# Step lists for all engines, an overlapped expert loop, new pooling and convolution steps, and fewer, larger spreading DMAs

## Chip, cores and metric

The program runs on the 8 cores of one Trainium2 chip. Each core takes 4 of the 32 images, as two pairs of images (p = 0 and 1), and no core waits for another. The metric is the device time of the slowest core in microseconds (us). PE is TensorE, DVE is VectorE, ACT is ScalarE, POOL is GpSimd, and SP is SyncE, which issues all DMAs.

## What is computed

Two blocks on x of shape (32, 64, 56, 56), each added to its input. The first one is attention against pooled keys, the second a mixture of 8 experts on every pixel, of which 2 are chosen:

```python
q = adaptive_avg_pool2d(ln(x), 16, 16); q = q + dwconv3x3(q, qconv_w, qconv_b)
q = layernorm(q) @ qw.T
for i, ps in enumerate([11, 8, 6, 4]):
    p = adaptive_avg_pool2d(ln(x), ps, ps); p = p + dwconv3x3(p, dconv_w[i], dconv_b[i])
k, v = layernorm(concat(pools)) @ kvw.T          # 237 keys, 8 heads of 8
o = (softmax(q k^T * SCALE) v) @ projw.T + projb
x = x + resize_bilinear(o, 56, 56)
t = ln(tokens(x)); rw, re = top_k(softmax(t @ router_w.T), 2)
x = x + t + sum_e combine[:, e] * (gelu(t @ w1[e] + b1[e]) @ w2[e] + b2[e])
```

## The kernel before

An image pair lies in SBUF as 128 rows (2 images of 64 channels) of 3136 pixels, cut into CHUNKS = 7 chunks of 448 pixels per pair, 14 in all. The order of the work in the first stage is written out by hand: ORDER_PE, ORDER_ACT, ORDER_DVE and ORDER_POOL are lists of steps, which `stage1_pe` and its like (lines 430, 620, 820, 923) turn into instructions. The engines run their own lists and meet by semaphores.

First stage, for each chunk: "center" (L442) makes the tokens with PE, "sq" (ACT, L629), "ssq" (DVE, L829), "stat" (ACT, L634 and L638) and "xn" (DVE, L837) normalise them, and "normalize" (L470) is the pooling on PE against the table `poolm`. Then for each pair: "evac" (ACT, L652 to L661) brings the five pooled grids to SBUF, "conv" (DVE, L785 and L788) makes the 3x3 convolution of the three larger grids and "conv_small" (POOL, L804 to L817) that of the two smaller ones; "gcen" (L480), "gvar" (L485), "gn" (L870) are the layer norm; "proj", "sel", "qk" make queries and keys. Attention goes by halves (p, b, n) with n = 0 to 7: "score" (PE, L406), "max" (DVE, L883), after 8 of them "shift" (PE, L566) and "add" (DVE, L890), then "exps" (PE, L413), "prob" (ACT, L708), and "pv" (PE, L578). "osum", "den", "recip" and "onorm" divide by the sums, "oproj" (L593) is the output projection, needed before the expert loop begins. "warm" and "warm_late" (L453, L449) are 20 idle steps of PE.

Second stage: `stage2_pe`, `stage2_act`, `stage2_dve` and `stage2_pool` are called once for each chunk k. A call does the experts of chunk k (8 units u: two matmuls at L1020, gelu on ACT at L1124, multiplication with the shares on DVE at L1183, called `weigh`, and the second layer at L1040), and, for later chunks, the share rows of k + 1 (`shares_to_rows` L973, `shares_out` L1082), the routing of k + 2 (`centre2` L962, `square2` L1072, ssq L1222, `norm_scale` L1269 on POOL, tokens scaled L1239, `high_part` L1090, `low_part` L1276 on POOL, `back_to_channels` L999, `tokens_out` L1104) and the resized attention of k + 3 (`resize_chunk` L987, L1162). PE's order in a call is fixed, with the last `second_layer(3)` at its end. Only 4 buffers hold weighed units (`hidc[:, u % 4, :]`), and 4 PSUM banks hold the units (P_Z). Two PSUM banks, P_FA and P_FB, are used in turn by `centre2` and by `back_to_channels`.

`spread_shares` on SP stores the 16 rows of shares to DRAM (L1416), waits until they have landed, and then issues 8 DMAs of 224 KB (L1428), each from DRAM to 64 partitions and 2 of the 8 units. The finished chunk goes out at L1441, and SP waits for it in its own order.

Of the kernel before, what the change touches and what calls it, by code (L numbers as in the profile page):

```python
# [88 lines left out]
M_ONE, M_EPS6, M_EPS5, M_RANK, M_NEGHALF = 0, 1, 2, 10, 18  # L89
M_WIDE = 26  # L90
# [1411 lines left out]
```

## Time and profile before

| | us |
|---|---|
| time, median of 3 runs (325.77 to 327.68) | 326.38 |
| time of the profiled execution | 324.93 |
| its span, slowest core | 322.7 |
| spans of the 8 cores | 317.1 to 322.7 |
| busy PE, DVE, ACT, POOL | 270.4, 216.0, 163.1, 109.9 |

The span runs from the first to the last instruction of the slowest core. The difference of 2.2 us to the time of the same execution lies around it. Busy time of PE overlaps with itself, since matmuls are pipelined: two starts tell more than one duration. Each fp32 matmul of the program is two instructions in the trace.

### The profile page before, as it was taken

The page shows a single profiled execution, that of the slowest core. Times are in us where ns is not written, and L with a number is a line of the kernel's source. Part 1 is how long each engine was busy: PE and PEld are TensorE (multiplying, and loading weights), DVE is VectorE, ACT ScalarE, POOL GpSimd, SP SyncE. Part 2 cuts the span into 40 slices and gives each one's busy share as a digit, 9 for nine tenths or more (in the row PEclk, how much of TensorE's full clock was granted, in tenths as well). Part 3 has the DMA queues.
Part 4 walks back from the last instruction along what each step waited for, and adds up shares of the span by engine and source line. Part 5 has one row for each costly group of instructions (what it writes and reads, how often), then busy time and mean ns, then how long its engine had stood idle before and what let it go on. Part 6 is the DMA issues. An engine that isn't in the chain of part 4 may idle for free.

```text
span 322.7 us, 4681 instructions; the slowest of 8 cores (317.1 to 322.7 us)
## 1 busy us (share of the span) xinstructions
PE 270.4 (84%) x1440; PEld 178.7 (55%) x1440; DVE 216.0 (67%) x499; ACT 163.1 (51%) x364; POOL 109.9 (34%) x230
## 2 busy tenths in 40 slices
PE   5499958357776886869999998999999999998896
PEld 5499937244343744558556465455555554664442
DVE  0355974988246434684887978878878878788453
ACT  1345334114652237356585575575665765755642
POOL 5004961500011002564354354444353442544200
PEclk9879978555957566766999999999999999999999
DMA  7997000000000000037769669469488487595691
GB/s 172 285 323 242 6 1 0 0 0 2 0 0 2 0 1 2 0 58 180 156 154 210 139 159 223 116 151 233 96 192 187 123 211 161 121 234 122 149 237 47
DMA packets 23641, 37.87 MB, mean 117 GB/s; under 512 B 3568, under 2 KB 22864, under 8 KB 23376
## 3 DMA queue, kind: packets, MB, share of 16 engines
q1 hardware_dynamic: 23616, 37.56, 49.0%
q8 instruction: 12, 0.20, 0.3%
q14 instruction: 13, 0.11, 0.1%
HBM read 33.94 MB, written 3.61 MB: 116 GB/s over the span
## 4 chain that ended last, share of the span: by engine, by line
PE 40%; DVE 25%; ACT 12%; issue 9%; POOL 7%; DMA 5%; SPq 1%; DVEq 0%; POOLq 0%; ACTq 0%
DVE prob L1183 9%; PE ps L1040 6%; PE ps L1020 4%; PE ps L470 4%; PE ps L962 4%; DVE pick L1209 4%; PE ps L578 4%; DMA xp<-in_x 3%; PE ps L406 3%; ACT prob L708 3%; PE ps L442 2%; PE ps L593 2%; ACT ps L1124 2%; PE ps L973 2%; ACT shares L1083 2%
## 5 line engine op out<-in xcount | busy, mean ns | idle before, releaser
L1124 ACT ACTIVATE ps<-ps,b 128x448 f32<-128x448 f32 x112 | 63.2, 605 | 26.8 <-PE ps L1020 26.7
L1040 PE MATMUL ps<-prob,w 128*64 128x448 f32 x224 | 65.2, 565 | 9.1 <-DVE prob L1183 9.1
L1020 PE MATMUL ps<-us,w1h 128*128 128x448 f32 x112 | 47.0, 420 | 0.0
L1183 DVE TENSOR_TENSOR prob<-ps,early 128x448 f32<-128x448 f32 x56 | 32.7, 617 | 14.6 <-ACT ps L1124 11.5
L1020 PE MATMUL ps<-us,w1l 128*128 128x448 f32 x112 | 41.5, 371 | 0.0
L1183 DVE TENSOR_TENSOR prob<-ps,prob 128x448 f32<-128x448 f32 x56 | 32.6, 617 | 11.9 <-ACT ps L1124 8.9
L1020 PEld LDWEIGHTS ps<-us,w1h 128*128 128x128 f32 x112 | 21.3, 190 | 29.8 <-issue 19.7
L708 ACT ACTIVATE prob<-ps 119x512 f32<-119x512 f32 (+1 forms) x32 | 17.7, 594 | 33.3 <-PE ps L413 33.2
L1040 PEld LDWEIGHTS ps<-prob,w 128*64 128x64 f32 x224 | 16.3, 134 | 31.7 <-DVE prob L1183 23.3
L1276 POOL TENSOR_TENSOR uts<-sq,uts 112x512 fp32r<-112x512 f32 x14 | 17.8, 1269 | 28.4 <-ACT uts L1090 28.4
L406 PE MATMUL ps<-qk 32*128 32x238 f32 x64 | 16.0, 459 | 13.5 <-DVE negmax L883 9.3
L883 DVE TENSOR_REDUCE negmax<-ps 128x2 f32<-128x474 f32 x32 | 19.4, 646 | 7.4 <-PE ps L406 7.2
L1269 POOL TENSOR_TENSOR rstd<-varr,misc 112x8 f32<-112x8 f32 x14 | 23.1, 1648 | 1.1
L1020 PEld LDWEIGHTS ps<-us,w1l 128*128 128x128 f32 x112 | 21.4, 191 | 1.0
L406 PEld LDWEIGHTS ps<-qk 32*128 32x128 f32 x64 | 11.2, 291 | 19.2 <-issue 16.5
L829 DVE TENSOR_REDUCE ssq<-sq 112x8 f32<-112x512 f32 x14 | 9.3, 680 | 18.4 <-ACT sq L629 18.4
L442 PE MATMUL ps<-center,xp 128*112 128x128 f32 x112 | 16.8, 307 | 4.4 <-DMA xp<-in_x 4.3
L413 PE MATMUL ps<-qk 32*119 32x256 f32 (+1 forms) x64 | 13.8, 432 | 6.5 <-ACT prob L708 6.5
L1097 ACT ACTIVATE top<-top 112x8 f32<-112x8 f32 x13 | 2.7, 209 | 32.7 <-POOL top L1284 32.7
L470 PE MATMUL ps<-poolm,xn 112*128 112x168 f32 x112 | 19.2, 330 | 0.0
L470 PEld LDWEIGHTS ps<-poolm,xn 112*128 112x128 f32 x112 | 18.5, 212 | 1.0 <-issue 1.0
L442 PEld LDWEIGHTS ps<-center,xp 128*112 128x112 f32 x112 | 15.5, 206 | 5.0 <-DMA xp<-in_x 4.9
(129 smaller groups left out, 499.2 us busy)
## 6 DMA issues: line engine op xcount, KB each, us to landing
early<-rows SPq DMA_DIRECT2D x56, 224.0 KB, 5.7
prob<-rows SPq DMA_DIRECT2D x56, 224.0 KB, 5.5
xp<-in_x SPq DMA_DIRECT2D x14, 224.0 KB, 8.9
out_x<-xp SPq DMA_DIRECT2D x14, 224.0 KB, 3.9
prob<-in_k_resize SPq DMA_DIRECT2D x1, 1792.0 KB, 12.5
poolm<-in_k_pool SPq DMA_DIRECT2D x1, 1286.2 KB, 10.8
rows<-exact SPq DMA_DIRECT2D x14, 28.0 KB, 1.8
prob<-in_wq SPq DMA_DIRECT2D x1, 256.0 KB, 6.8
```

Source lines behind the costliest of these rows:

```text
L406: return nc.tensor.matmul(bank(P_S + n % 2, 128, NKE, 256 * g), qk[r, p, b, g, 128 * qt:128 * qt + 128], qk[r, p, b, g, NQ:NTE], start=Tru ...
L413: return nc.tensor.matmul(bank(P_E + n % 2, KEYS[kt], NQ, NQ * g), qk[r, p, b, g, at:at + KEYS[kt]], qk[r, p, b, g, 0:NQ], start=True, sto ...
L442: i = pe.matmul(bank(P_TOK[n % DEEP], TILE, 128, 128 * j), xp[:, p, at:at + TILE], center[:, 0:128], start=True, stop=True)
L470: i = pe.matmul(place.rearrange("p (a r) -> p a r", a=2)[:, :, 0:G1], xn[:, (CHUNKS * p + k) % DEEP, 128 * j:128 * j + 128], poolm[:, loc: ...
L708: act.activation(prob[0:n, b, u, a, :, :].rearrange("p g q -> p (g q)"), bank(P_E + a, n, 2 * NQ), ACT.Exp, scale=SCALE).then_inc(prob_rea ...
L883: dve.tensor_reduce(negmax[:, b, qt, :, row:row + 1], src, AX_X, ALU.max, negate=True).then_inc(max_ready, 1)
L1020: i = pe.matmul(bank(P_Z[u % 4], 128, CHUNK), w[:, 128 * e:128 * e + 128], us[:, (CHUNKS * p + k) % RING, b, :], start=(w is w1h), stop=(w ...
L1040: pe.matmul(ps[C * b:C * b + C, P_Y, 0:CHUNK], w2[:, e, :], hidc[:, u % 4, :], start=False, stop=(e == EPAIRS - 1), skip_group_check=True) ...
L1124: act.activation(z, z, ACT.Gelu, bias=b1[:, e:e + 1]).then_inc(hid_ready, 1)
L1183: dve.tensor_tensor(hidc[:, u % 4, :], bank(P_Z[u % 4], 128, CHUNK), weights[chunk % 2][:, u, :], ALU.mult).then_inc(hidc_ready, 1)
L1269: pool.tensor_tensor(rstd2[:, :], varr[:, :], misc[0:TILE, M_NEGHALF:M_NEGHALF + G], ALU.pow).then_inc(rstd2_ready, 1)
L1276: pool.tensor_tensor(uts[:, :, :, C:2 * C].rearrange("p j b c -> p (j b) c"), ut[:, :, :, :].rearrange("p j b c -> p (j b) c"), uts[:, :, ...
```

## The change

- All engines run step lists to the end. The tables hold the first stage and the entry to the expert loop (up to part of chunk 3), and BODY_PE, BODY_ACT, BODY_DVE, BODY_POOL and BODY_SP are repeated for c = 2 to 16 with chunk numbers counted from c. The stage2 functions are gone; their parts ("first", "open", "second", "gelu", "weigh", "y", "top" and so on) are steps. Routing and resize work is one step of the pipeline earlier, and `hidc` holds 8 units. The attention of pair 1 and the first chunks' routing are interleaved, and the experts of chunk 0 start before "oproj" of pair 1.
- The sums of pair 1 are inverted by way of DRAM (four small DMA steps, "invert" on DVE).
- Pooling: the table has only the columns that a tile of 2 image rows touches (28 to 52 for each half, 44 mostly, in place of 84) and holds the means. `poolm` has 2320 columns in place of 2940, and is loaded after the seven chunks of pair 0. "evac" has 8 instructions in place of 16.
- Convolution: the 16x16 grid goes by products on ACT ("plane") and sums on POOL ("plane_sum"); for pair 0 the small grids are products on ACT and one reduction on DVE; DVE keeps the 11x11 and 8x8 grids.
- The shift of a half is 2 transposes in place of 4. The copy of `resize` (3584 columns) is POOL's in place of DVE's. The idle steps of PE are gone. P_E has 3 banks for pair 1.
- A chunk's shares are stored with 2 DMAs and spread with 4 DMAs of 448 KB, each onto 64 partitions and 4 units.

```diff
-    ("warm", 0, 0), ("center", 0, 0), ("center", 0, 1), ("warm", 0, 1), ("warm", 0, 2), ("center", 0, 2),
...
+    ("center", 0, 0), ("center", 0, 1), ("center", 0, 2), ("center", 0, 3), ("center", 0, 4), ("center", 0, 5),
...
+HIDC = 8
...
-        hidc = prob_half[:, 4 * CHUNK:8 * CHUNK].rearrange("p (u n) -> p u n", u=4)
+        hidc = prob_half[:, 0:HIDC * CHUNK].rearrange("p (u n) -> p u n", u=HIDC)
...
+        def conv_product(p, i, tap, dst):
+            dst = dst.rearrange("p (h w) -> p h w", w=POOLS[i])
+            return nc.scalar.activation(dst, conv_source(p, i, tap), ACT.Identity if tap == 0 else ACT.Copy,
+                                        **({"bias": convb[:, i:i + 1]} if tap == 0 else {}), scale=convw[:, i, tap:tap + 1])
...
+                elif s[0] == "plane_sum":
+                    tap, turn = s[2], (TAPS - 1) * p + s[2] - 1
+                    after(pool, plane_ready, TAPS * p + tap + 1)
+                    if tap > 1:
+                        after(pool, plane_added, turn)
+                    total = grids[:, p, 0:NQ]
+                    pool.tensor_tensor(total, total, planes[:, turn % 3, :], ALU.add).then_inc(plane_added, 1)
...
+        def repeated(steps):
+            return [(s[0], c + s[1], *s[2:]) for c in range(ENTRY, ALL + 3) for s in steps if c + s[1] < ALL]
...
-            for k in range(3, CHUNKS):
+            for k in range(2, CHUNKS):
                 load(0, k)
+            sp.dma_start(poolm[:, :], t["k_pool"]).then_inc(pool_in, 16)
...
-                for half in range(2):
-                    for b in range(2):
-                        for odd in range(2):
-                            first = EXPERTS * b + 4 * half + odd
-                            sp.dma_start(weights[slot][64 * odd:64 * odd + 64, 4 * half + b:4 * half + b + 3:2, :],
-                                         rows_dram[slot, first:first + 3:2, :].partition_broadcast(64)
-                                         ).then_inc(weights_ready[slot][half], 16)
...
+                for odd in range(2):
+                    sp.dma_start(weights[slot][64 * odd:64 * odd + 64, 4 * half:4 * half + 4, :]
+                                 .rearrange("p u n -> p (u n)"),
+                                 rows_dram[slot, odd, 4 * half * CHUNK:(4 * half + 4) * CHUNK].partition_broadcast(64)
+                                 ).then_inc(weights_ready[slot][half], 16)
```

PE in the expert loop, one chunk of the kernel before (L1020 first layer, L1040 second layer, L962 `centre2`, L973 share rows, L987 resize, L999 back to channels):

```order
L1040 MATMUL ps<-prob,w 64x448 x2
L1020 MATMUL ps<-us,w1h 128x448
L1020 MATMUL ps<-us,w1l 128x448
L1020 MATMUL ps<-us,w1h 128x448
L1020 MATMUL ps<-us,w1l 128x448
L1040 MATMUL ps<-prob,w 64x448 x2
L987 MATMUL ps<-resize,osplit 128x448 x4
L999 MATMUL ps<-eye,uts 128x112 x8
L1040 MATMUL ps<-prob,w 64x448 x2
```

The same engine in the repeated body of the changed kernel (L1251 first layer, L1273 second layer, L1236 back, L1198 `centre2`, L1209 share rows):

```order
L1273 MATMUL ps<-prob,w 64x448 x4
L1251 MATMUL ps<-us,w1h 128x448
L1251 MATMUL ps<-us,w1l 128x448
L1236 MATMUL ps<-eye,uts 128x112 x8
L1251 MATMUL ps<-us,w1h 128x448
L1251 MATMUL ps<-us,w1l 128x448
L1273 MATMUL ps<-prob,w 64x448 x4
L1198 MATMUL ps<-center,xp 112x144 x4
L1209 MATMUL ps<-eye,share 128x112 x4
```

The second layer comes in two groups of four units, with first-layer units of the next chunk ahead of it and between.

PE at the end of the attention of pair 1, before (L578 is "pv", L449 idle steps, L593 "oproj" of pair 1):

```order
L578 MATMUL ps<-prob,val 32x256 x16
L449 MATMUL ps<-eye 128x128 x2
L999 MATMUL ps<-eye,uts 128x112 x8
L962 MATMUL ps<-center,xp 112x144 x4
L449 MATMUL ps<-eye 128x128 x2
L973 MATMUL ps<-eye,share 128x112 x4
L987 MATMUL ps<-resize,osplit 128x448 x2
L593 MATMUL ps<-wp,onorm 128x64 x8
L999 MATMUL ps<-eye,uts 128x112 x8
L1020 MATMUL ps<-us,w1h 128x448
```

And in the changed kernel (L537 is "exp", L703 "pv", L1261 and L1264 open the sum of chunk 0):

```order
L537 MATMUL ps<-qk 118x256 x4
L1224 MATMUL ps<-resize,osplit 128x448 x2
L1261 MATMUL ps<-us,stack 128x448 x2
L1264 MATMUL ps<-shares,b2s 128x448
L537 MATMUL ps<-qk 118x256 x2
L703 MATMUL ps<-prob,val 32x256 x16
L1236 MATMUL ps<-eye,uts 128x112 x8
L1251 MATMUL ps<-us,w1h 128x448
```

The first expert unit follows the last "pv" with one step between; "oproj" of pair 1 stands behind the fifteenth first-layer unit.

SP at the entry to the loop in the changed kernel, where the small DMAs of the sums stand between the stores (L1564) and the spreads (L1578):

```order
L1564 DMA rows<-exact 4x2x448 x2
L1578 DMA early<-rows 64x1792 x2
L1598 DMA sums_rows<-osum 4x1024
L1578 DMA early<-rows 64x1792 x2
L1603 DMA sums<-sums_rows 128x32
L1564 DMA rows<-exact 4x2x448 x2
L1608 DMA parts_rows<-sums 128x32
L1578 DMA prob<-rows 64x1792 x2
L1615 DMA den<-parts_rows 32x1024 x4
L1564 DMA rows<-exact 4x2x448 x2
L1578 DMA prob<-rows 64x1792 x2
```

Before, each store was followed by its 8 spreading DMAs and nothing else but the output of a chunk.

## Rows read from the trace of the kernel before

**Rows 1.** Windows by stage: us, busy (count) per engine, PEclk, DMA share, GB/s

```profile
0.00:30.80 30.80, 22.94 (x147) 22.39 (x147) 11.43 (x18) 10.48 (x29) 8.80 (x18) 0.89 0.91 265
58.80:117.00 58.20, 40.48 (x244) 26.71 (x248) 35.78 (x73) 20.83 (x39) 5.18 (x12) 0.59 0.00 1
117.00:146.40 29.40, 22.30 (x150) 15.54 (x150) 16.09 (x41) 14.56 (x28) 12.94 (x25) 0.67 0.14 28
146.40:191.10 44.70, 42.79 (x204) 27.00 (x203) 33.48 (x83) 28.30 (x59) 18.93 (x41) 0.96 0.76 166
191.10:322.70 131.60, 120.03 (x559) 68.25 (x557) 98.88 (x237) 77.55 (x164) 47.90 (x106) 1.00 0.70 162
```

**Rows 2.** The same view of one chunk's period in the loop

```profile
208.60:221.20 12.60, 11.83 (x60) 7.02 (x58) 10.14 (x26) 7.94 (x17) 5.50 (x12) 1.00 0.75 172
```

**Rows 3.** PE's timeline of one period: start, us, operation, count, [idle before]

```profile
222.21 1.50 PE L1040 MATMUL ps<-prob,w 128*64 128x448 f32 x4 [0.77 <-DVE prob L1183]
223.64 0.47 PE L1020 MATMUL ps<-us,w1h 128*128 128x448 f32 x1
...
224.56 1.14 PE L962 MATMUL ps<-center,xp 128*112 128x144 f32 x8
...
226.95 0.56 PE L1031 MATMUL ps<-us,stack 128*128 128x448 f32 x2
...
227.65 0.97 PE L1040 MATMUL ps<-prob,w 128*64 128x448 f32 x4
228.55 0.47 PE L1020 MATMUL ps<-us,w1h 128*128 128x448 f32 x1
...
232.60 0.67 PE L987 MATMUL ps<-resize,osplit 128*128 128x448 f32 x2
233.11 0.93 PE L999 MATMUL ps<-eye,uts 112*128 112x112 f32 x8
234.82 1.12 PE L1040 MATMUL ps<-prob,w 128*64 128x448 f32 x3 [0.78 <-DVE prob L1183]
```

**Rows 4.** The chain that ended last, in order of time: start, us, what

```profile
3.52 10.65 DMA xp<-in_x
...
30.90 0.76 ACT early L652 x7
...
45.02 2.00 PE ps L480 x2
...
58.76 0.80 PE ps L406 x4
...
133.30 0.60 ACT osum L715
...
141.27 3.68 PE ps L593 x16
...
146.44 1.52 PE ps L1020 x4
...
306.41 5.46 DMA prob<-rows
...
319.53 0.63 DVE xp L1260
```

**Rows 5.** POOL's timeline before its first convolution

```profile
29.24 0.45 POOL L766 TENSOR_TENSOR b2s<-prob,b2s 32x128 fp32r<-32x128 f32 x1
```

**Rows 6.** The timeline of the same period, POOL, DVE and SP

```profile
229.23 5.12 SPq L1428 DMA_DIRECT2D prob<-rows  x8
...
231.34 1.27 POOL L1276 TENSOR_TENSOR uts<-sq,uts 112x512 fp32r<-112x512 f32 x1 [2.27 <-ACT uts L1090]
...
231.57 1.11 DVE L1209 TENSOR_TENSOR pick<-pick,top 112x64 f32<-112x64 f32 x1
...
234.01 0.23 DVE L1209 TENSOR_TENSOR pick<-pick,top 112x64 f32<-112x64 f32 x1
```

**Rows 7.** The window in which one chunk's shares are spread

```profile
229.20:240.00 10.80, 1.00 0.88 179
```

More of the change, by code:

```diff
@@ new lines @@
+    ("score", 1, 1, 0), ("shift", 1, 0), ("oproj", 0), ("score", 1, 1, 1), ("exp", 1, 0, 0), ("score", 1, 1, 2),
+    ("resize", 0), ("score", 1, 1, 3), ("exp", 1, 0, 1), ("score", 1, 1, 4), ("exp", 1, 0, 2), ("score", 1, 1, 5),
+    ("exp", 1, 0, 3), ("score", 1, 1, 6), ("exp", 1, 0, 4), ("score", 1, 1, 7), ("resize", 1), ("centre2", 0),
+    ("shift", 1, 1), ("exp", 1, 0, 5), ("exp", 1, 0, 6), ("exp", 1, 0, 7), ("exp", 1, 1, 0), ("exp", 1, 1, 1),
+    ("exp", 1, 1, 2), ("exp", 1, 1, 3), ("exp", 1, 1, 4), ("pv", 1, 0, 0), ("back", 0), ("pv", 1, 0, 1),
@@ new lines @@
+    ("second", 1, 0), ("first", 1, 5), ("first", 1, 6), ("oproj", 1), ("back", 3), ("resize", 4), ("first", 1, 7),
+    ("second", 1, 1), ("centre2", 4), ("second", 1, 2), ("second", 1, 3), ("first", 2, 0), ("first", 2, 1),
+    ("rows", 3), ("first", 2, 2), ("open", 2), ("first", 2, 3), ("resize", 5), ("first", 2, 4), ("first", 2, 5),
+    ("second", 2, 0), ("first", 2, 6), ("back", 4), ("first", 2, 7), ("second", 2, 1), ("first", 3, 0),
+    ("centre2", 5), ("second", 2, 2), ("second", 2, 3), ("first", 3, 1), ("first", 3, 2), ("rows", 4),
@@ L115 @@
+    ("first", 3, 3), ("first", 3, 4), ("open", 3),
 ]
 ORDER_ACT = [
[L117 to L120 removed]
@@ new lines @@
+BODY_PE = [
+    ("first", 1, 5), ("resize", 4), ("first", 1, 6), ("first", 1, 7), ("second", 1, 0), ("second", 1, 1),
+    ("first", 2, 0), ("back", 3), ("first", 2, 1), ("second", 1, 2), ("second", 1, 3), ("centre2", 4), ("rows", 3),
+    ("first", 2, 2), ("first", 2, 3), ("first", 2, 4), ("open", 2),
+]
+BODY_ACT = [
+    ("high", 4), ("gelu", 2, 6), ("gelu", 2, 7), ("gelu", 3, 0), ("tokens", 4, 0), ("tanh", 4), ("pair", 4),
+    ("tokens", 4, 1), ("gelu", 3, 1), ("square2", 5), ("shares", 4), ("gelu", 3, 2), ("gelu", 3, 3), ("gelu", 3, 4),
+    ("gelu", 3, 5),
+]
@@ new lines @@
+BODY_DVE = [
+    ("scale_tokens", 3, 1), ("top", 3, 2), ("weigh", 1, 4), ("weigh", 1, 5), ("top", 3, 3), ("top", 3, 4),
+    ("top", 3, 5), ("weigh", 1, 6), ("weigh", 1, 7), ("attention", 4), ("split_attention", 5), ("y", 1),
+    ("weigh", 2, 0), ("weigh", 2, 1), ("ssq2", 4), ("top", 4, 0), ("top", 4, 1), ("weigh", 2, 2), ("weigh", 2, 3),
+    ("scale_tokens", 4, 0),
+]
+BODY_POOL = [
+    ("scale", 4), ("low", 4), ("gap", 4), ("expert_shares", 4),
+]
+BODY_SP = [
+    ("store", 5), ("out", 2), ("spread", 5, 0), ("spread", 5, 1),
```

1099 lines of the change are left out of this document (592 added, 507 removed).

## The prediction

> **What bounds the kernel now.** I read the windows by stage first [rows 1], then one period of the expert loop [rows 2, 3], then the chain that ended last [rows 4]. The reader is to see three regimes. The loop (146.4 us to the end, 176 us) keeps PE at its upper clock level, 2.4 GHz, and busy 120.0 of 131.6 us; one chunk takes 12.6 us [rows 2]. The attention stage (58.8 to 117.0) is bound by no engine: PE 40.5, DVE 35.8, ACT 20.8 of 58.2 us, and a mean granted clock of 0.59, so most of it at 1.2 GHz; each half waits for the engine before it. Then come joints where nearly nothing overlaps: the load of the pooling table ahead of x (the chunk that PE waits for lands at 14.2 [rows 4]), 14 us between the first "evac" and "gcen", and 13.1 us between "osum" of pair 1 and the first expert matmul, with "oproj" 3.68 us in it [rows 4].
>
> In a period PE's starts give its own work [rows 3]: two first-layer units 0.92 (223.64 to 224.56), so eight 3.7; the opening of the sum 0.70; a group of two second-layer units 0.90, so four 3.6; `centre2` and the share rows 1.47 (224.56 to 226.95 less two units); resize 0.51; back 0.95. Sum 10.9 us. The rest of 12.6 is 0.77 of waiting ahead of the last group, 0.53 by which that group is longer than the others (1.43, it waits for its second unit), and 0.4 of small gaps. So the loop is near PE's own work, with 1.7 us per chunk to gain at most, while the stages ahead of it hold the larger waits.
>
> **The change part by part**, against the span of 322.7.
>
> (a) To the first "evac". Before, PE waits until 14.2 for x chunk 3, because the 1.3 MB table stands before it, and "evac" starts at 30.9 [rows 4]. Now all x chunks of pair 0 come first; five or six "center" steps are done when the table, 0.4 MB of x later, lands at about 14.2 + 0.4 MB / 265 GB/s [rows 1], 15.8. Seven "normalize" and two "center" steps are left, 1.0 each at the upper level: 24.6. Gain 6.3. Bounds: if PE runs this at 1.2 GHz, since the idle steps that kept it busy are gone, the nine steps take up to twice as long and the gain is 0; if they hide behind each other wholly, 8.
>
> (b) From there to the first score. Before 27.9 us, of which 14.1 to "gcen" (the four small "conv_small" instructions per tap pair on POOL) and 13.7 behind it [rows 4]. The new POOL work for pair 0 is 8 sums of 256 columns. The nearest row is a two-input POOL instruction of 512 columns, 1.27 us [rows 6]; half of it and the whole are the ends, 5.1 and 10.2 us for eight, and I take 7.6, since DVE convolutions run beside them. But the sums stand behind POOL's constants, which ended at 29.7 [rows 5], and whose place and data do not move: 29.7 + 7.6 = 37.3, against 45.0. So the earlier "evac" is partly wasted, and "gcen" comes 7.5 earlier. Behind it the chain is the same (PE's fp32 steps at the lower level), less 1.7 us of pooling matmuls, which are half as wide and fewer between. First score at 49.5 in place of 58.8: (a) and (b) together gain 9.3, bounds 5 and 12. The "resize" copy, 3584 columns, is now on POOL behind the sums; 3 us or so that only "resize" of chunk 0, 40 us later, waits for.
>
> (c) First score to the last "add": 58.2 us. The shift is 2 transposes less in four places, 0.5 us each at the lower clock, 2; DVE loses the 16x16 convolution of pair 1 and the copy of `resize`, some 6 us of work, of which I count 4, because DVE is 61% busy here and part of it stood in the way of "max". Gain 6, bounds 2 and 12. "plane" products enter ACT, which has 37 us free.
>
> (d) Last "add" (117) to the first expert unit (146.4): 29.4 us. Now only "exp", "prob", "pv" of pair 1 and the routing of chunks 0 and 1 stand ahead. Eight "prob" steps and their exps 7.5, "pv" 1.3, back, tokens and `centre2` of chunk 1 4.5, shares of chunk 0 and the last three "prob" 4.5, "pv" 3, back 0.7: 21.5. The sums of pair 1, `oproj` 3.68 and its wait leave the path. Gain 7.9, bounds 4 and 13.
>
> (e) First unit to unit 5 of chunk 3 (44.7 us before, the middle of the fourth period). DVE has 28 `weigh`, three and a half routings and six adds, 35 us if it never waits, and starts some 3.5 us after PE. I add 2 for the SP list, where the spread of chunk 1 waits for "invert" and its second half for the store of chunk 2. 40.5. Gain 4.2, bounds 0 and 8.
>
> (f) The rest, 131.6 us. PE's work stays 10.9; its wait for the last group goes, since eight `hidc` buffers and first-layer units of the next chunk stand in between. What is late next: DVE. Its 10.14 us [rows 2] hold 0.9 of being held up (below), so 9.25, and once per chunk it must wait for the last second-layer group (0.9, less the 0.6 add ahead of it and some latency, 0.5). The third is the pair of banks P_FA and P_FB: from `centre2` to the end of back are 9.5 us [rows 3], the copies of the tokens add about 1, so 10.5 per chunk, and the next `centre2` must wait for that. Three bounds at 10 to 11 that meet in fixed orders: I take 0.5 above the largest, 11.4; ends 10.9 and 12.6. Eight full periods 91.2; two without resize or routing 9.5 and 9.0; the last half chunk 7.1; 1.0 for the last shares; from the last add 2.5 to the end as now (319.5 + 0.6 to 322.7 [rows 4]). Sum 120.3. Gain 11.3. In the tail before, PE waited 5.46 us for the last spread [rows 4]; here the shares are made a chunk ahead.
>
> The one SP queue: 4 DMAs and 2 stores replace 9, so at 0.64 us each [rows 6] SP is free sooner. A chunk moves 1.8 MB by spreading; before, 10.8 us at 179 GB/s and 0.88 of the engines' time [rows 7]. At 11.4 us per chunk the share is 0.75 x 12.6 / 11.4 = 0.83 with unchanged packets.
>
> Sum: 322.7 - 9.3 - 6.0 - 7.9 - 4.2 - 11.3 = 284.0. With 2.2 us around the span the profiled time would be 286.2, and the median stood 1.45 above the profiled time: 287.7.
>
> **A rule against the trace.** At 231.57 a small DVE comparison took 1.11 us, and the same form 0.23 at 234.01; it ended as POOL's subtraction of 231.34 to 232.61 did [rows 6]. So the two shut each other out, 0.9 us per chunk. In the new body "low" follows the scaling of the tokens as before and the next comparisons stand two `weigh` later, so I count a third of it. The Trainium skill, "SBUF — State Buffer", section "SBUF: two separate sides", says that a DVE operation with two SBUF inputs and a GpSimd operation that reads SBUF take one shared port pair, and whichever comes first holds it for its whole instruction. By that rule the trace agrees, and if each chunk paid in full, the period would be 0.6 us longer and the time 294.
>
> **Rivals.**
> 1. The loop does not get shorter, 12.4 to 12.6 us: DVE's waits, the two banks or "low" move into each other. For: three bounds within 1 us. Against: PE waited for a buffer of units, and these double. Ten periods by 1.1: 299. Chance 0.21.
> 2. The front does not gain: PE at 1.2 GHz without idle steps, or plane products, sums and constants late. For: clock 0.59 in attention [rows 1]. (a) to (c) give 5 in place of 15.3: 298. Chance 0.10.
> 3. All joints close and the loop runs at PE's work, 10.9: 5 us from the loop, 10 from (b) to (e): 273. Chance 0.17.
> 4. Half-speed spreading. Each DMA goes to 64 partitions; if one ran at half of the 265 GB/s of the loads [rows 1] and they went one at a time, 1.8 MB would take 13.9 us, with 0.26 MB of output and store 14.9, and a period of 14.9 gives 287.7 + 10 x 3.5 = 323. If the four issues of 0.64 did not overlap with it either, 17.5 and 349; it ends slower than before from a period of 15.4, in the lower part of this. Against it: the same halves were written before at 179 GB/s, two in flight. In the Trainium skill, "SBUF — State Buffer", section "Door 1: The DMA port swizzle", the rate of a DMA depends on how many of 16 ports its partitions reach, and 64 neighbours reach half. Chance 0.04, of which 0.02 within 0.5%.
> 5. The lists do not do what they say, a step waits for one further back and the pipeline falls apart at the entry: 335. Chance 0.01.
>
> **How the numbers follow.** Forecast 0.47 (280 to 295 by its own bounds). Rivals 1 and 2 end at 299 and 298, rival 3 at 273. A range from 274 to 303 leaves out most of rival 3 below, and the slow cases above. 0.5% is about what a measurement of this kernel can tell. Faster 0.95, same 0.02, slower 0.03.
>
> **What would show it.** "evac" of pair 0 at 24 to 25, "gcen" near 38, first score near 49.5; last "add" near 101.5; first unit near 123; unit 5 of chunk 3 near 163.5; periods of 11.4 with PE waiting under 0.5 us in each. Wrong it would be if DVE waits for a DMA in many periods (rival 4), if the period stays at 12.5 with PE idle ahead of `centre2` or back (rival 1), or if POOL is not done with the constants when the planes are ready and all later steps slide.

## The result, and the profile after

The changed kernel takes 292.64 us, the median of 4 runs (289.22 to 293.58); the kernel before, run beside it, takes 327.03 us. The ratio is 0.889 (95% 0.878 to 0.900). The prediction was 287.7, with a range from 274 to 303. Ratios leave disturbed runs out and medians do not, so differences between kernels are given by their ratios, in parts of the 327 us; the ratios of the changed kernel and of the experiments all128 and best rest on two runs each.

The profiled execution took 289.22 us with a span of 287.3, on core 7. The windows of its stages answer to [rows 1 and 2]; the columns are the same: stretch, length, busy time and count of PE, PEld, DVE, ACT and POOL, granted clock, share of the DMA engines, GB/s.

```profile
0.00:23.84 23.84, 18.35 (x122) 17.06 (x123) 9.78 (x15) 8.96 (x23) 4.49 (x11) 1.00 0.91 247
23.84:52.66 28.82, 22.45 (x125) 19.15 (x124) 18.57 (x37) 17.76 (x60) 14.86 (x18) 0.76 0.23 74
52.66:102.51 49.85, 42.66 (x247) 29.91 (x246) 33.81 (x69) 24.32 (x55) 13.30 (x29) 0.67 0.00 1
102.51:119.70 17.19, 15.16 (x119) 10.14 (x119) 11.94 (x36) 13.00 (x26) 9.07 (x17) 0.76 0.12 32
...
183.65:250.59 66.94, 63.91 (x346) 40.64 (x345) 56.51 (x150) 47.35 (x102) 33.10 (x73) 1.00 0.81 187
```

The stages end at the first "evac", the first score, the last "add" and the first expert unit. The attention stage is 49.9 us long (58.2 in [rows 1]), the way from the last "add" to the first unit 17.2 (29.4). The last row holds six chunks of the loop: 11.16 us each in place of 12.6 [rows 2], of which PE works 10.65.

The chain that ended last, in order of time (start, us, what), shows what the loop waits for, where [rows 4] had a single such wait at the end:

```profile
185.54 0.55 ACT exact L1294
186.10 0.64 SPq L1564
186.79 2.61 DMA rows<-exact
190.01 6.76 DMA early<-rows
197.39 0.61 DVE prob L1422
...
201.33 6.51 DMA prob<-rows
...
264.38 0.64 SPq L1564
265.06 2.72 DMA rows<-exact
268.39 6.98 DMA prob<-rows
275.44 0.64 DVE prob L1422
276.21 1.09 PE ps L1251 x2
...
284.24 0.62 DVE xp L1430
```

`exact` is the copy of a chunk's shares, `rows<-exact` its store to DRAM, `early<-rows` and `prob<-rows` the spreading, L1422 `weigh`. From the copy to the first weighing are 12 us, more than a period. PE's and DVE's timelines show what that costs (start, us, operation, [idle before, and for what]):

```profile
200.43 0.45 PE L1251 MATMUL ps<-us,w1h 128*128 128x448 f32 x1 [0.74 <-DVE prob L1422]
...
276.21 0.71 PE L1251 MATMUL ps<-us,w1h 128*128 128x448 f32 x1 [3.48 <-DVE prob L1422]
```

```profile
196.84 1.16 DVE L1422 TENSOR_TENSOR prob<-ps,early 128x448 f32<-128x448 f32 x2 [1.09 <-DMA early<-rows]
207.92 1.16 DVE L1422 TENSOR_TENSOR prob<-ps,prob 128x448 f32<-128x448 f32 x2 [0.52 <-DMA prob<-rows]
218.90 1.16 DVE L1422 TENSOR_TENSOR prob<-ps,early 128x448 f32<-128x448 f32 x2 [0.42 <-DMA early<-rows]
...
275.44 2.21 DVE L1422 TENSOR_TENSOR prob<-ps,prob 128x448 f32<-128x448 f32 x4 [3.03 <-DMA prob<-rows]
```

PE waits 0.7 us or so in a chunk for `weigh`, which waits for the DMA, and 3.48 us ahead of the last chunk (2.7 to 3.5 on the eight cores).

### The profile page after: what moved, and what is told of

Its sections match the earlier page's. It is cut to its first block, busy times and chain, and to the rows that moved or that the text cites. A ratio compares the mean times of both kernels' runs of the same rounds, so it can differ in the third digit from the quotient of the medians.

```text
span 287.3 us, 4723 instructions; the slowest of 8 cores (280.6 to 287.3 us)
## 1 busy us (share of the span) xinstructions
PE 248.0 (86%) x1380; PEld 169.0 (59%) x1380; DVE 198.0 (69%) x478; ACT 170.0 (59%) x388; POOL 112.5 (39%) x228
## 4 chain that ended last, share of the span: by engine, by line
PE 33%; DMA 17%; DVE 13%; POOL 12%; issue 10%; SPq 7%; ACT 6%; POOLq 0%; DVEq 0%
PE ps L1273 8%; DMA prob<-rows 7%; PE ps L1251 6%; DMA early<-rows 4%; DVE negmax L1084 3%; DMA prob<-in_b 3%; DMA rows<-exact 3%; PE ps L1198 3%; SPq L1529 3%; POOL rstd L1439 2%; DVE prob L1422 2%; POOL early L1157 2%; PE ps L530 2%; DVE early L973 2%; PE ps L767 2%
## 5 line engine op out<-in xcount | busy, mean ns | idle before, releaser
L1251 PE MATMUL ps<-us,w1h 128*128 128x448 f32 x112 | 47.7, 426 | 10.4 <-DVE prob L1422 10.2
L1273 PE MATMUL ps<-prob,w 128*64 128x448 f32 x224 | 49.6, 556 | 0.0
L1251 PE MATMUL ps<-us,w1l 128*128 128x448 f32 x112 | 41.8, 373 | 0.0
L1251 PEld LDWEIGHTS ps<-us,w1h 128*128 128x128 f32 x112 | 21.5, 192 | 32.2 <-issue 30.6
L1422 DVE TENSOR_TENSOR prob<-ps,prob 128x448 f32<-128x448 f32 x56 | 32.1, 615 | 10.6 <-DMA prob<-rows 7.9
L1422 DVE TENSOR_TENSOR prob<-ps,early 128x448 f32<-128x448 f32 x56 | 32.2, 616 | 6.8 <-DMA early<-rows 2.4
L576 PE MATMUL ps<-center,xp 128*112 128x128 f32 x112 | 20.4, 349 | 9.6 <-DVE xn L1036 5.6
L1273 PEld LDWEIGHTS ps<-prob,w 128*64 128x64 f32 x224 | 14.2, 137 | 21.1 <-issue 13.4
L892 ACT ACTIVATE prob<-ps 119x512 f32<-119x512 f32 (+1 forms) x32 | 17.8, 596 | 13.0 <-PE ps L537 12.8
L576 PEld LDWEIGHTS ps<-center,xp 128*112 128x112 f32 x112 | 18.1, 237 | 11.3 <-issue 6.7
L1251 PEld LDWEIGHTS ps<-us,w1l 128*128 128x128 f32 x112 | 21.8, 194 | 0.8
L1198 PEld LDWEIGHTS ps<-center,xp 128*112 128x112 f32 x112 | 15.0, 185 | 9.0 <-DVE xp L1348 6.5
L1285 ACT ACTIVATE sq<-ps 112x512 f32<-112x512 f32 x14 | 8.4, 598 | 18.6 <-PE ps L1198 18.6
L1198 PE MATMUL ps<-center,xp 128*112 128x144 f32 x112 | 18.0, 307 | 1.4 <-ACT us L1322 1.4
L1028 DVE TENSOR_REDUCE ssq<-sq 112x8 f32<-112x512 f32 x14 | 9.4, 680 | 12.8 <-ACT sq L792 12.8
L1436 POOL TENSOR_TENSOR varr<-ssq,misc 112x8 f32<-112x8 f32 x14 | 2.9, 204 | 38.2 <-DVE ssq L1390 38.2
L1322 ACT ACTIVATE us<-ps 128x448 fp32r<-128x448 f32 x28 | 14.6, 535 | 4.7 <-PE ps L1236 4.7
```

What stands on the lines that cost most here:

```text
L576: i = pe.matmul(bank(P_TOK[n % DEEP], TILE, 128, 128 * j), xp[:, p, at:at + TILE], center[:, 0:128], start=True, stop=True)
L892: act.activation(prob[0:n, b, u, a, :, :].rearrange("p g q -> p (g q)"), bank(exp_bank(p, b, m), n, 2 * NQ), ACT.Exp, scale=SCALE).then_in ...
L1198: i = pe.matmul(bank((P_FA, P_FB)[j // 2], TILE, 144, 144 * (j % 2)), xp[:, p, at:at + TILE], center[:, :], start=True, stop=True)
L1251: i = pe.matmul(bank(P_Z[u % 4], 128, CHUNK), w[:, 128 * e:128 * e + 128], us[:, c % RING, b, :], start=(w is w1h), stop=(w is w1l))
L1273: pe.matmul(ps[C * b:C * b + C, P_Y, 0:CHUNK], w2[:, e, :], hidc[:, u % HIDC, :], start=False, stop=(e == EPAIRS - 1), skip_group_check=Tr ...
L1322: act.activation(us[:, c % RING, b, :], bank((P_FA, P_FB)[b], 128, CHUNK), ACT.Copy).then_inc(us_ready, 1)
```

## The experiments

Since the cores of one execution differ by 7 us and more, the steps are compared by the median over the eight cores. This table is worked out from each core's timelines, in us from the start; "period" is the mean over the adds of chunks 3 to 11, "last two" the time from the add of chunk 11 to that of chunk 13.

| kernel | evac 0 | gcen 0 | first score | last add | first unit | unit 5, chunk 3 | period | last two |
|---|---|---|---|---|---|---|---|---|
| before | 27.5 | 42.7 | 55.6 | 113.4 | 143.2 | 188.2 | 12.7 | 19.4 |
| changed | 24.6 | 39.4 | 50.8 | 100.7 | 118.0 | 161.0 | 11.3 | 20.8 |
| table_early | 26.9 | 41.0 | 52.1 | 102.4 | 119.9 | 163.4 | 11.2 | 21.0 |
| sums_first | 24.8 | 38.8 | 52.9 | 103.7 | 121.3 | 164.2 | 11.2 | 20.6 |
| dve_conv1 | 24.4 | 39.4 | 50.3 | 103.9 | 122.5 | 165.2 | 11.3 | 19.9 |
| idle_steps | 24.6 | 40.1 | 51.2 | 101.3 | 119.2 | 163.2 | 11.4 | 20.3 |
| hidc4 | 24.3 | 39.5 | 50.5 | 101.9 | 119.8 | 163.1 | 11.4 | 19.7 |
| no_respread | 24.7 | 39.8 | 51.0 | 102.8 | 121.2 | 163.6 | 10.6 | 16.5 |
| quarters8 | 24.6 | 39.9 | 50.9 | 102.1 | 120.0 | 162.8 | 10.7 | 18.7 |
| all128 | 25.0 | 40.0 | 50.8 | 102.2 | 120.8 | 163.8 | 10.7 | 16.6 |
| best | 24.3 | 39.6 | 50.9 | 101.0 | 118.7 | 162.7 | 11.3 | 19.7 |

Kernels with the same code up to a mark differ there by up to 2 or 3 us from one execution to the next; a difference of 1 us in "last add" or later says nothing. The stretch from "unit 5, chunk 3" to the end of each core leaves the front out. Its median is 131.2 us before, 121.2 in the changed kernel, 120.9 in hidc4, 115.2 in quarters8, and 112.1 in no_respread and in all128.

**Eight DMAs in place of four (spread8).** The spreading alone undone:

```diff
-                for odd in range(2):
-                    sp.dma_start(weights[slot][64 * odd:64 * odd + 64, 4 * half:4 * half + 4, :]
-                                 .rearrange("p u n -> p (u n)"),
-                                 rows_dram[slot, odd, 4 * half * CHUNK:(4 * half + 4) * CHUNK].partition_broadcast(64)
-                                 ).then_inc(weights_ready[slot][half], 16)
+                rows = rows_dram[slot].rearrange("o (u n) -> o u n", n=CHUNK)
+                for b in range(2):
+                    for odd in range(2):
+                        first = 4 * half + b
+                        sp.dma_start(weights[slot][64 * odd:64 * odd + 64, first:first + 3:2, :],
+                                     rows[odd, first:first + 3:2, :].partition_broadcast(64)
+                                     ).then_inc(weights_ready[slot][half], 16)
```

> The changed kernel with one part undone: each chunk's shares are spread by eight DMAs of 224 KB again, in place of four of 448 KB; stores, layout in DRAM, lists and buffers stay. Theory A (the DMAs are a chain of latencies, not a rate: a chunk's store, 2.7 us, then 7.3 us to landing): the first half still lands about 7 us after its issue, SP spends 4.9 us in place of 2.4 us per chunk on issues, the second half lands about 2 us later where it is not needed at once. Time +0 to +3 us against the 292.6 of the changed kernel. Theory B (a DMA of 448 KB onto 64 partitions is slow by itself, and eight small ones in flight would use more of the DMA engines): landing falls, DVE's 10.3 us of waiting for DMAs mostly go, time -4 to -8 us.

Measured: 292.5 us, ratio 0.895 (0.889 to 0.901), so the same as the changed kernel. Theory B, that larger DMAs are slower, falls. The four DMAs gave and cost nothing that could be measured.

**The same in the kernel before (before_spread4).** Two stores and four DMAs of 448 KB, as in the changed kernel, in the code of before.

> The kernel before with only the new spreading: two stores and four DMAs of 448 KB per chunk in place of one and eight of 224 KB. Theory A (latency): SP issues for 2.7 us less per chunk, but the first half's landing moves from about 5.6 to 7 us after issue, since each DMA carries twice as much; PE waits in this kernel for the last group, not for the shares. Time within 2 us of the kernel before. Theory B (64 neighbouring partitions halve the rate of the larger DMA): the last landing comes 4 us or more later in each chunk, the period passes 12.6 us, time +10 us or more.

Measured: 328.5 us, ratio 1.004 (1.000 to 1.008): no change that counts, as theory A had it. There the loop is paced by PE's lists, at 12.7 us per chunk, and does not ask for the shares sooner. Only the last two chunks answer: 21.3 us (median) in place of 19.4.

**No spreading after chunk 1 (no_respread).**

```diff
                 slot = c % 2
+                if c > 1:
+                    if half == 0:
+                        sp.wait_ge(stored, 32 * (c + 1))
+                    return
```

> The changed kernel without spreading DMAs from chunk 2 on (the experts' weights of chunks 0 and 1 are used again, so the output is another one); stores and all other work stay. Theory A (the shares' way through DRAM is on the path): the waits of DVE for these DMAs, 10.3 us by the page, go, and with them most of PE's 10.2 us of waiting for the weighing: time -6 to -10 us, period 10.8 us. Theory B (the order of the lists with PE's own work of 10.6 us of 11.16 per period bounds the loop, and the waits for DMAs stand beside others that end at the same time): only the last wait of 3.5 us goes and PE's clock stays up behind it: -3 to -5 us, period 11.1 us.

Measured: 278.7 us, ratio 0.856 (0.852 to 0.860), by the ratios 11 us less than the changed kernel, of which 9 lie behind unit 5 of chunk 3. That is the upper end of theory A. On all eight cores the period is 10.6 us from chunk 4 on, and the last two chunks take 16.5 in place of 20.8. DVE's timeline on core 7:

```profile
211.22 0.62 DVE L1430 TENSOR_TENSOR xp<-ps,xp 128x448 f32<-128x448 f32 x1 [0.84 <-PE ps L1273]
...
221.86 0.62 DVE L1430 TENSOR_TENSOR xp<-ps,xp 128x448 f32<-128x448 f32 x1 [0.84 <-PE ps L1273]
```

The two adds stand 10.64 us apart, which is PE's own work of a chunk. So DVE, POOL and the two banks hold nothing up: what the loop of the changed kernel has above PE's work is the spreading.

**Four buffers (hidc4).** `HIDC = 4` in place of 8.

> The changed kernel with four buffers for weighted units in place of eight (HIDC), all lists as they are. Theory A (the eight buffers are what lets first-layer units of the next chunk stand ahead of the second-layer groups): weighing waits for second-layer groups again, the period grows by 0.8 to 1.5 us, time +8 to +15 us. Theory B (the order of the lists alone gives the gain, four buffers would do): +0 to +2 us.

Measured: 292.1 us, ratio 0.896 (0.890 to 0.901), period 11.4. Theory A falls: the order of the lists takes PE's wait ahead of the last group away, and the four further buffers are not needed for that. They are not without effect: the shortest period of each core is 11.0 us here and 10.6 to 10.8 in the changed kernel. While the spreading sets the pace this costs nothing; with a quicker spreading it was not tried.

**Spreading by quarters (quarters8).** One semaphore for each pair of units, so that `weigh` of the first two waits for a quarter of the bytes:

```diff
-            if u % 4 == 0:
-                dve.wait_ge(weights_ready[c % 2][u // 4], 32 * (c // 2 + 1))
+            if u % 2 == 0:
+                dve.wait_ge(weights_ready[c % 2][u // 2], 32 * (c // 2 + 1))
...
-                after(sp, hidc_ready, UNITS * (c - 2) + 4 * half + 4)
-                for odd in range(2):
+                for e in (2 * half, 2 * half + 1):
+                    after(sp, hidc_ready, UNITS * (c - 2) + 2 * e + 2)
+                    for odd in range(2):
+                        sp.dma_start(weights[slot][64 * odd:64 * odd + 64, 2 * e:2 * e + 2, :]
+                                     .rearrange("p u n -> p (u n)"),
+                                     rows_dram[slot, odd, 2 * e * CHUNK:(2 * e + 2) * CHUNK].partition_broadcast(64)
+                                     ).then_inc(weights_ready[slot][e], 16)
```

> The changed kernel with its spreading cut by quarters: for each pair of units two DMAs of 224 KB (64 partitions each), with a semaphore of its own, so that weighing the first two units waits for a quarter of the bytes and not for half. From the trace of the changed kernel: the DMA engines' share is 1.0 at about 225 GB/s for 8 us of each 11, so a half (0.9 MB) takes 4 us there and a quarter 2. Theory A (what the loop waits for is the first half's bytes at the full rate, behind route and store): the first weights are there 2 us sooner, periods go from 11.2 to 10.7, the last wait of 3.5 us falls to 1.5: time -5 to -9 us against the changed kernel's 292.6. Theory B (it is the latency of store and spread whatever the size; more DMAs add issue time): within 2 us of 292.6.

Measured: 285.2 us (283.9 to 287.8), ratio 0.876 (0.872 to 0.881). By the ratios this is 4 us less than the changed kernel, by the stretch behind unit 5 of chunk 3 it is 6: theory A. It is the fastest of the kernels that compute the whole result. The median period is 10.7; two cores keep some chunks of 11 to 12.8 us, where the DMA is still late. SP spends 4.97 us per chunk on its 8 issues, and six of the eight cores have a mean period of 10.7 all the same. The edit also lets SP issue each quarter as soon as its own two buffers are free; in the changed kernel SP waits for that by 0.5 us at most, so it is the lesser part, but the two were not separated.

**One DMA for each quarter, onto all 128 partitions (quarters4).** The difference is against quarters8.

```diff
-                    for odd in range(2):
-                        sp.dma_start(weights[slot][64 * odd:64 * odd + 64, 2 * e:2 * e + 2, :]
...
+                    sp.dma_start(weights[slot][:, 2 * e:2 * e + 2, :].rearrange("p u n -> p (u n)"),
+                                 rows_dram[slot, :, 2 * e * CHUNK:(2 * e + 2) * CHUNK].unsqueeze(1)
+                                 .broadcast_to([2, 64, 2 * CHUNK])).then_inc(weights_ready[slot][e], 16)
```

> As quarters8, but each quarter is one DMA of 448 KB onto all 128 partitions (two rows of DRAM, each read for 64 partitions). Theory A (rate set by bytes alone): the same time as quarters8 within 1.5 us, SP has half the issues. Theory C (a DMA onto 64 neighbouring partitions reaches only a part of the engines' ports, so one onto 128 moves faster): the landing of a quarter falls by 1 us or more against quarters8, the GB/s of a busy stretch rises above 225 towards the 247 to 269 of the loads, time 2 to 4 us below quarters8.

Measured: 681.7 us, 2.09 times the kernel before; both theories fall. A window of its loop (core 5):

```profile
206.00:217.00 11.00, 5.36 (x17) 2.25 (x15) 2.35 (x5) 4.01 (x8) 1.26 (x1) 0.77 0.13 51
```

PE is busy less than half of the window. The DMA engines are busy 0.13 of their time, as 2 of 16 would be, at 51 GB/s. The source of the DMA begins with a dimension of 2.

**The same size, but one row for all 128 partitions (all128).** The shares of the even experts go to all partitions, so the output is another one; `partition_broadcast(128)` stands in place of the two rows.

> As quarters4, four DMAs of 448 KB onto 128 partitions per chunk, but each reads one row for all 128 partitions (so the odd experts' units get the even ones' shares, and the output is another one). quarters4 took 682 us, with 0.14 of the DMA engines' time at 53 GB/s while a chunk was spread. Theory A (the two rows, the first dimension of that DMA, are all it was divided by, so 2 of 16 engines carried it, 0.125 of their time): with 128 rows to divide all engines work again, the share in a spreading stretch is 1.0, time 283 to 289. Theory B (a DMA onto both halves of the partitions, or 448 KB a quarter, is slow by itself): 400 us and more. If 64 neighbouring partitions hold a DMA back (which 128 would not), a spreading stretch moves more than 225 GB/s and landing falls below the 5.4 to 6.1 us of quarters8; if not, both stay.

Measured: ratio 0.854 (0.847 to 0.862); the four runs lie between 279.6 and 294.5 us, with a median of 283.7. Theory A on the first question: with 128 rows to divide, all engines work. And on the second, 64 partitions do hold a DMA back. Windows of 1 us in which a chunk is spread, first the changed kernel (core 7), then all128 (core 2):

```profile
214.00:215.00 1.00, 1.00 (x7) 0.66 (x6) 0.90 (x5) 0.26 (x2) 0.56 (x1) 1.00 1.00 244
215.00:216.00 1.00, 1.00 (x10) 0.75 (x8) 0.97 (x4) 1.00 (x2) 0.41 (x2) 1.00 1.02 222
216.00:217.00 1.00, 1.00 (x7) 0.52 (x8) 1.00 (x2) 0.97 (x6) 0.35 (x2) 1.00 1.10 229
```

```profile
221.00:222.00 1.00, 1.00 (x7) 0.49 (x8) 1.00 (x2) 0.97 (x6) 0.34 (x3) 1.00 0.97 387
222.00:223.00 1.00, 1.00 (x8) 0.29 (x5) 0.16 (x2) 0.53 (x2) 0.92 (x4) 1.00 1.06 430
223.00:224.00 1.00, 1.00 (x10) 0.97 (x10) 1.00 (x3) 0.00 (x0) 0.73 (x3) 1.00 0.91 369
```

Both fill the engines' time; one moves 222 to 244 GB/s and the other 369 to 430. Over all windows with a share of 0.97 or more between 185 and 255 us, on cores 0, 2, 5 and 7, the means are 225 to 232 GB/s for the changed kernel, 240 to 249 for quarters8 and 333 to 364 for all128. The period is PE's 10.6 on nearly every chunk and the last two take 16.5, as without spreading at all.

**One store, and the last chunk's shares sooner (best).** quarters8 with one 28 KB store (each spreading DMA then reads two rows) and, for chunk 13, the second round of picks ahead of two `weigh` steps on DVE and `tanh` and `pair` ahead of `tokens` on ACT.

> The spreading by quarters (quarters8: 285.2 us), and two small things more on the way of a chunk's shares: the store is one DMA of 28 KB again in place of two of 14 KB (so each spreading DMA reads two rows, 8 rows apart), and for chunk 13 alone the second round of picks, `tanh` and `pair` stand one place earlier on DVE and ACT. Theory A (the way from route over store and spread to the first weights is what is left of the waits): the store lands 0.7 us sooner in each chunk, the shares of chunk 13 are ready 1.1 us sooner; the periods above 10.7 us get fewer, and the end, from the add of chunk 12 to that of chunk 13, falls from 8 to 10 us towards the 7.0 that it takes without spreading: time -1 to -3 us against 285.2. Theory B (with quarters the store's 0.7 us is hidden, and what is left is the rate of the DMA engines that eight cores share): within 0.7 us of 285.2.

Measured: ratio 0.887 (0.879 to 0.895), worse than quarters8; neither theory. The seven runs lie far apart, 290.4 to 304.3 us, with a median of 296.2. The chain of core 2 shows the place:

```profile
231.66 5.03 DMA rows<-exact
236.71 0.58 SPq L1584
237.33 4.36 DMA early<-rows
```

The store, 2.6 to 3.5 us in the changed kernel, takes 5.0, and most periods are 11 to 12.6 from chunk 7 on. The store's form and the reading of two rows were changed together, and the steps of chunk 13 with them; which of them does it was not separated.

**Four runs on the front.** The first moves the table back to its place after x chunk 2, the second the expert weights' conversion behind the sums on POOL.

> The changed kernel with the order of loads of before: the pooling table after x chunk 2 of pair 0, then chunks 3 to 6. Theory A (POOL's constants end at 32.3 and cover it): the first evac, at 23.8, comes up to 2 us later, and gcen at 39.4 stays within 1 us; time within 1 us. Theory B (the order of loads gave the 7 us by which evac came sooner, and these pass on): evac at 28 to 31, gcen at 43 or later, time +3 to +6 us.

Measured: 291.1 us, ratio 0.894 (0.890 to 0.897), so no change. "evac" comes 2.3 us later, "gcen" 1.6, the first score 1.3. The time is theory A's, but the reason is only half that: "gcen" does move, and what of it reaches the first score is too little to be seen in the time.

> The changed kernel with one step moved on POOL: the expert weights' conversion (casts of w1 and b2, 28.4 to 32.3 in the trace) stands behind the plane sums and the rounding of sel and stack. Theory A (the constants hold the sums up, as the prediction said): sums begin by 27 in place of 32.3, ACT's waits of 1.7 us for them go, and the first gcen, at 39.4, comes 2 us sooner, not 5, since DVE's convolutions and small sum end at 38.7 and behind them nothing moves but ACT's and DVE's small waits. First score 2 us sooner; time 0 to -2 us, since attention is bound elsewhere. Theory B (DVE's convolutions and small sum are late anyway): gcen within 0.7 us, time unchanged.

```diff
-    ("attention_constants", 0), ("expert_weights", 0), ("plane_sum", 0, 1), ...
-    ("round", 0), ("resize_made", 0), ...
+    ("attention_constants", 0), ("plane_sum", 0, 1), ...
+    ("round", 0), ("expert_weights", 0), ("resize_made", 0), ...
```

Measured: 292.6 us, ratio 0.890 (0.884 to 0.895), "gcen" 0.6 us sooner: theory B. POOL on core 1 of this kernel:

```profile
27.51 0.64 POOL L1157 TENSOR_TENSOR early<-early,planes 128x256 f32<-128x256 f32 x1 [3.08 <-ACT planes L1015]
...
33.24 5.57 POOL L1157 TENSOR_TENSOR early<-early,planes 128x256 f32<-128x256 f32 x6 [2.62 <-ACT planes L1015]
```

The sums begin before 28 and then wait for ACT's products, so they end where they ended before.

> The changed kernel with one part undone for pair 1: its 16x16 convolution stands on DVE again, nine steps inside `conv` (1, tap), and ACT's nine `plane` products and POOL's eight `plane_sum` of pair 1 are left out of the lists. Theory A (DVE's load in attention is what the new convolution takes off the path, as step (c) counted with 4 us): DVE gets 9 steps of about 0.5 to 0.6 us between first score and the gcen of pair 1 (68.7), that gcen and the last add come 3 to 5 us later, time +3 to +5 us. Theory B (DVE has slack there: 34 of 50 us busy, and the score-max chain of two banks is what counts): gcen 1 to 2 us later, time 0 to +2 us.

Measured: 293.6 us, ratio 0.896 (0.891 to 0.902). "gcen" of pair 1 comes 1.6 us later (68.4 in place of 66.8), and first score to last "add" takes 53.6 us in place of 49.9. The stage answers as theory A said, "gcen" as theory B. The whole is 2 us longer by the ratios, which is within the intervals.

> The changed kernel with the ten idle steps of PE (two 128x128 matmuls each) put back into the front as before, at the same places between `center` and `normalize`. Theory A (the steps were not needed: PE runs the front to 24 us at a granted clock of 1.00 without them, and falls behind 30 us for want of work that ten short steps don't give): evac at 24 to 25, mean clock of 24 to 53 us within 0.05 of 0.76, time 0 to +1.5 us. Theory B (they keep the clock up, and their loss is a part of what attention still takes at 1.2 GHz): clock of 24 to 53 us above 0.85, first score 1 to 2 us sooner, time -1 to -3 us.

Measured: 291.2 us, ratio 0.886 (0.880 to 0.892). The granted clock between 24 and 53 us is 0.82, 0.94, 0.88 and 0.94 on cores 0, 2, 4 and 7, where it was 0.88, 0.88, 0.71 and 0.76. Core 7:

```profile
24.00:53.00 29.00, 22.46 (x166) 20.27 (x164) 19.89 (x40) 19.45 (x71) 15.76 (x20) 0.94 0.22 69
```

On cores 1, 3, 5 and 6 it is 0.94, 0.89, 0.87 and 0.94, where it was 0.88 on each. The first score is at 51.2 in place of 50.8. So the clock is higher with the idle steps on most cores, as theory B said, but no time that could be measured follows from it. That PE waits for others there would explain it and was not tested.

## Why the prediction was right, and where it was not

The range held the time, and the forecast was 4.9 us low. By the prediction's own steps, against the slowest core of each kernel and by the medians over the eight cores:

| step | predicted gain | slowest core | medians |
|---|---|---|---|
| (a) + (b) to first score | 9.3 | 6.1 | 4.8 |
| (c) to last "add" | 6.0 | 8.3 | 7.9 |
| (d) to first unit | 7.9 | 12.2 | 12.5 |
| (e) to unit 5 of chunk 3 | 4.2 | 0.9 | 2.0 |
| (f) the rest | 11.3 | 7.8 | 8.7 |
| sum | 38.7 | 35.4 | 35.9 |

On the slowest cores three steps fell short by 10.0 us together, and two gave 6.6 more. That the sum is near is in part luck.

**(a)** gave 24.6 for "evac"; it was 23.84. The number was good, but the gain was not 6.3 in general: the step began from the slowest core of before, whose "evac" at 30.8 was the latest of eight (26.8 to 30.8). By the medians the gain is 2.9, and the order of the loads is 2.3 of it (table_early).

**(b)** gave 37.3 for the end of the sums and 49.5 for the first score; they were 39.1 and 52.7, with "gcen" at 39.4. The sums took 6.8 us, near the 7.6 taken, but started at 32.3:

```profile
29.27 2.17 POOL L948 TENSOR_TENSOR w1l<-prob,w1h 128x512 fp32r<-128x512 f32 x1
31.39 0.34 POOL L949 CAST b2s<-prob 128x128 fp32r<-128x128 f32 x1
31.81 0.45 POOL L951 TENSOR_TENSOR b2s<-prob,b2s 32x128 fp32r<-32x128 f32 x1
32.33 6.78 POOL L1157 TENSOR_TENSOR early<-early,planes 128x256 f32<-128x256 f32 x8
```

The statement that failed is that "gcen" hangs on POOL's constants alone. With them out of the way (sums_first), ACT's products and DVE's convolutions and small sum, which ends at 38.7, are late at the same time. The changed kernel shows it too: on five of its cores POOL stops between two sums for ACT's products, on core 0 for 4.20 us, and on all eight the sums end between 38.6 and 40.2. From "gcen" to the score the medians shrink from 12.9 to 11.4 us, near the 1.7 that the step had; on core 7 it is 13.3. The prediction's sign of being wrong, constants that are not done when the products are there, showed on this core: ACT's first product is ready at 26.2 and the sums start at 32.3. This step too began from a core whose first score, 58.8, was the latest of eight (54.0 to 58.8).

**(c)** counted 4 us for DVE's lighter load; undoing it for pair 1 costs 3.7 in that stage. The 2 us more that were gained were not traced.

**(d)** set eight "prob" steps and their exps at 7.5 us in a row. PE does the eight exps in one piece of 4.3, and "pv" follows at once; that term was too large.

```profile
102.40 4.31 PE L537 MATMUL ps<-qk 32*118 32x256 f32 x16
106.64 1.94 PE L703 MATMUL ps<-prob,val 119*32 119x256 f32 x16
```

**(e)** failed in size. The stretch takes 43.8 us in place of 40.5, with PE busy 37.7 of its first 41.2:

```profile
124.93 1.06 PE L1224 MATMUL ps<-resize,osplit 128*128 128x448 f32 x4 [1.29 <-ACT shares L1295]
129.99 0.35 PE L1198 MATMUL ps<-center,xp 128*112 128x144 f32 x1 [0.78 <-ACT us L1322]
140.67 1.97 PE L767 MATMUL ps<-wp,onorm 128*128 128x64 f32 x16 [0.64 <-POOL onorm L756]
```

The step took DVE as the bound. What holds PE here, by these waits, are the routing steps and `oproj` of pair 1, which were moved into this stretch: they left the path of (d) and came back on that of (e). The spreads of chunks 2 and 3 matter little: no_respread leaves them out and takes 42.4 (median) where the changed kernel takes 43.0. Those of chunks 0 and 1 stand in both. Which of the waits counts was not tested.

**(f)** gave 91.2 us for eight periods; they took 91.4 (170.9 to 262.3, the adds of chunks 3 and 11 on core 7). The number was right and the reason wrong. It named DVE, the two banks and 0.5 us of friction as late next; no_respread has all of these and runs at 10.64. What was late next is the way of the shares: store, 2.7 us, and the first half of the spreading, about 7 us from issue to landing, in a queue that runs at 225 to 232 GB/s. The prediction named this as a sign of being wrong: DVE waiting for a DMA in many periods. It came, on core 7 in six of these eight periods, though the range held. The step also said that the wait for the last spread, 5.46 us, goes, since "the shares are made a chunk ahead". The 5.46 of [rows 4] is the DMA's own time, and PE worked beside nearly all of it. Its wait behind it was 0.23 us on that core, and at most 1.62 on the others:

```profile
312.63 1.50 PE L1040 MATMUL ps<-prob,w 128*64 128x448 f32 x4 [0.23 <-DVE prob L1183]
```

In the changed kernel this wait is 3.48 us on core 7 and 2.7 at least on every core, so it grew and did not go, and PE's clock falls behind it:

```profile
262.00:272.00 10.00, 9.04 (x43) 4.83 (x42) 5.36 (x10) 5.34 (x10) 1.12 (x5) 1.00 0.83 171
272.00:276.20 4.20, 0.73 (x4) 0.35 (x3) 1.17 (x3) 1.13 (x2) 0.00 (x0) 0.80 1.02 218
276.20:284.20 8.00, 7.95 (x27) 4.59 (x27) 3.77 (x7) 2.44 (x4) 0.00 (x0) 0.68 0.41 107
```

From the add of chunk 11 to that of chunk 13 are 21.95 us on this core, where the step had 19.5 (9.5, 9.0 and 1.0) and no_respread needs 16.5. That is 2.4 of the 3.5 us by which (f) was short. And the eight `hidc` buffers that the step named as a reason for PE's other wait to go are worth nothing at this pace (hidc4).

**The rivals.** Rival 1 (periods of 12.4 to 12.6) did not come: 11.3. Rival 2 gave 5 for (a) to (c); they gave 14.4. Rival 3 asked for a loop at PE's work, and no_respread and all128 show that it was one step away; I gave no reason why it should fail, and the DMAs were that reason. Rival 4 put the spreading at half the rate and called it unlikely. In its mechanism it was true: a DMA onto 64 partitions moves about two thirds of what one onto 128 moves. Its price was wrong, because this had been so in the kernel before too ([rows 7]: 179 GB/s at a share of 0.88; in its windows of full share 232 to 239), and the issues overlap with it. I should have put the bytes of a chunk at the rate of a full window, 1.8 MB at 230 GB/s, 8 us, and the store's 2.7 in front of them, against a period of 11.

**The shared port.** The comparison of [rows 6] is still held up, by less, in the chunk looked at. POOL's subtraction starts at 213.29 and takes 1.27; on DVE:

```profile
214.17 0.48 DVE L1362 TENSOR_TENSOR pick<-pick,top 112x64 f32<-112x64 f32 x1
214.68 0.23 DVE L1370 TENSOR_TENSOR pick<-pick,misc 112x64 f32<-112x64 f32 x1
```

That is 0.25 us per chunk, near the third of 0.9 that was counted, and since the loop runs at PE's work without the spreading, it is worth nothing. The full 0.9 us in each chunk, for which the prediction worked out 294, did not come.

## What to carry to other kernels

When a change takes PE's own waits out of a loop, put the slow way of each small result (copy, store, DMA, wait) beside the new period, with the DMA's bytes at the rate of a full window; a way that was hidden in the longer period may be what is late next. A wait for half of a large transfer can be cut to a quarter by one more semaphore; here this was worth 4 to 6 us, more than the number of DMAs, the buffers or the order of loads. And a stage that answers to an edit says little about the end: the front edits moved marks by up to 4 us and the time by nothing that could be measured.

## What the hardware showed that was not expected

A DMA whose pattern begins with a dimension of 2 (quarters4) kept the engines busy 0.13 of the time and moved 51 GB/s; as many bytes to the same partitions with 128 in front (all128) moved 333 to 364. The Trainium skill, "DMA: Bandwidth & Descriptors", section "Why a DMA increments its semaphore by 16 and not by 1", says that a DMA is divided over the largest number of engines, up to 16, that divides the slowest dimension of both its sides. By that rule the two traces agree, with 2 of 16 in the first.

At full share of the engines, DMAs onto 64 neighbouring partitions moved 225 to 249 GB/s, even with the two halves of the partitions one after the other in one queue, and DMAs onto 128 moved 333 to 364. The Trainium skill, "SBUF — State Buffer", section "Door 1: The DMA port swizzle", has this as half the ports, and its section "Can I just issue two DMAs to hit both halves?" says that two such DMAs serialize. The trace agrees with both, though the factor is 1.5 and not 2. A spreading of the right shares in which one DMA reaches both halves, with the expert's units laid out so that neither half belongs to one expert, was not tried. An estimate from all128 and the changed kernel: 9 us by the stretch behind unit 5 of chunk 3 (112.1 and 121.2), 11 by the ratios (0.854 and 0.889).
